# Transfer sizes and order, gather order and added products of zeros in a field-pair interaction kernel

## The chip, the cores and the metric

The kernel runs on the 8 cores of one Trainium2 chip. Each core computes 128 of the 1024 samples by itself, and nothing passes between cores. The metric is the device time of the slowest core, in microseconds (us). The profile shows one execution; its views are of the slowest core, core 0, unless another is named.

## The reference, cut to what matters

```python
e = jnp.stack([tbl_f[ids[:, f]] for f in range(40)], axis=1)   # (1024, 40, 128), gathered rows
row, col = pairs i < j of the 40 fields                         # 780 pairs
p, q = e[:, row, :], e[:, col, :]
z = jnp.einsum('bnd,end,bne->bn', p, kernel, q)                 # kernel (128, 780, 128)
h = jnp.concatenate([z, dense_ctx], axis=1)                     # (1024, 796)
h = jnp.maximum(h @ W_top1 + b_top1, 0.0)                       # 512 columns
h = jnp.maximum(h @ W_top2 + b_top2, 0.0)                       # 256 columns
y = h @ W_top3                                                  # 1 column
```

All of it is in float32. The 780 pair kernels of 128 x 128 are 51 MB, and each core reads all of them.

## The kernel before

**Units.** The 780 pairs are put in an order (`ordered_pairs`) in which a field j is first needed as late as possible, and cut into 195 units of 4 pairs, 128 x 512 floats of kernel each (256 KB). For a unit, TensorE multiplies the transposed rows xT of field j with the unit's kernel columns into one of 6 PSUM banks (`unit`, L480; the product is L504). Then either VectorE multiplies by the rows of the fields i and sums (L407), or VectorE multiplies (L400) and ScalarE sums (L381). The sums are columns of h.

Unit 30 and 31 further units (every eighth up to 86, every fourth from 94) are split: POOL (GpSimd) writes the kernel block as a rounded high part (L342) and the rest (L344), does the same with the transposed field (L328, L331), and TensorE takes three faster products (L500 to L502). POOL's work is one list in a fixed order (L348): gathers with the key `gathered_before`, parts of fields with the key `transposed_before + 1`, parts of a unit u with the key u - 9.

**Transfers.** SP issues the kernel transfers in order into a ring of 48 units (L286 to L293). `LOAD_SIZES` (L39) has eight of 2 units (512 KB), 22 of 8 units (2 MB) and three of 1 unit. Transfer l waits until transfer l - 2 has landed (L290), so two are in flight. A row of a transfer is the piece of one partition: 4 KB for 2 units, 16 KB for 8, and in memory one partition's row lies 390 KB behind the other's. Between them SP issues biases, dense_ctx and blocks of W1, from transfer `SMALL_AT` on.

**Gathers.** POOL fetches the rows of one field with one indirect DMA each (L320), 128 rows of 512 bytes. Fields 0 to 11 go out at once; from field 12 on a gather waits until a kernel transfer has landed (`gather_after`, L200; fields 12 to 14 wait for transfer 6), and stands in POOL's list behind other work (`GATHER_EVERY`, L162).

**Transposes.** Before given units TensorE transposes gathered fields (`fill_misc`, L441; L453) into one PSUM bank, and ScalarE copies them to xT (L367). Field 12 stands before unit 13, field 16 before unit 27. Blocks of h are transposed likewise (L460) for layer 1 (L475), the last one after the last unit; layer 2 (L531) and the output (L538) follow.

Of the kernel before, what the change touches and what calls it, by code (L numbers as in the profile page):

```python
# [28 lines left out]
PART = 128  # L29
FIELDS, EMBED, DENSE = 40, 128, 16  # L30
PAIRS = FIELDS * (FIELDS - 1) // 2
# [4 lines left out]
BLOCKS = -(-IN1 // PART)  # L36


LOAD_SIZES = [2] * 8 + [8] * ((UNITS - sum([2] * 8) - 3) // 8) + [1] * 3  # L39
RAW = 48  # L40
IN_FLIGHT = 2

RING = 6

# [1 line left out]
SPLITS = 4  # L46
SPLIT_LEAD = 9

GATHER_EVERY = 3
MISC_BANK, H1_BANK, Y_BANK = 6, 7, 0  # L50
L2_BANKS = (5, 4)
FIELD_SLOTS = 12


GATHERS_FIRST = 12
GATHERS_AFTER = (0, 0, 0, 0, 0, 0, 3, 3, 3, 3, 3, 2)


FIRST_FIELDS = 8
SMALL_AT, W2_AT = 9, 25  # L60
X_LEADS = {0: 1, 1: 3, 2: 4, 4: 6}
Z_LAG = 10
BLOCK_LAG = 4

# [78 lines left out]

def load_of(u):
    return max(l for l, (first, _) in enumerate(LOADS) if first <= u)

# [51 lines left out]
def gather_after(f):  # L200

    n = f - GATHERS_FIRST
    if n < 0:
        return None
    l = 0
    while n >= GATHERS_AFTER[min(l, len(GATHERS_AFTER) - 1)]:
        n -= GATHERS_AFTER[min(l, len(GATHERS_AFTER) - 1)]
        l += 1
    return l


def tower(nc, dense_ctx, ids, tables, kernels, W1, b1, W2, b2, W3, y):
    ctx = ExitStack()
    with ctx:
        def sb(name, shape, dt=F32):
            return ctx.enter_context(nc.sbuf_tensor(name, shape, dt))

        def sem(name):
            return ctx.enter_context(nc.semaphore(name))
# [18 lines left out]
        idx = sb("idx", [PART, FIELDS], I32)  # L238
        ident = sb("ident", [PART, PART])
        ones = sb("ones", [1, PART])  # L240
        psum = ctx.enter_context(nc.psum_tensor("psum", [PART, 8 * COLS], F32))

        ids_loaded = sem("ids_loaded")
# [4 lines left out]
        bias_loaded = sem("bias_loaded")  # L248
        w_loaded = sem("w_loaded")
        ident_ready = sem("ident_ready")  # L250
        misc_filled = sem("misc_filled")
        x_ready = sem("x_ready")
        x_high_ready = sem("x_high_ready")
# [20 lines left out]
        def raw_cols(u, start=0, stop=COLS):  # L274
            return k_raw[:, (u % RAW) * COLS + start:(u % RAW) * COLS + stop]
# [3 lines left out]
        @block.sync  # L279
        def _(sp):  # L280
            def load_w1(q):
                rows = min(PART, IN1 - q * PART)
                sp.dma_start(w1[0:rows, q, :], W1[q * PART:q * PART + rows, :]).then_inc(w1_loaded[q], 16)

            sp.dma_start(idx[:, :], ids).then_inc(ids_loaded, 16)
            for l, (u, n) in enumerate(LOADS):  # L286
                if u + n > RAW:

                    sp.wait_ge(dots_ready, u + n - RAW)
                if l >= IN_FLIGHT:  # L290
                    sp.wait_ge(k_loaded[l - IN_FLIGHT], 16)
                sp.dma_start(raw_cols(u, 0, n * COLS),  # L292
                             kernels[:, u * COLS:(u + n) * COLS]).then_inc(k_loaded[l], 16)  # L293
                if l == SMALL_AT:
                    sp.dma_start(bias1[:, :], b1).then_inc(bias_loaded, 16)
                    sp.dma_start(bias2[:, :], b2).then_inc(bias_loaded, 16)
                    sp.dma_start(h[:, 0:DENSE], dense_ctx).then_inc(dense_loaded, 16)
                if l >= SMALL_AT and (l - SMALL_AT) % 3 == 0 and (l - SMALL_AT) // 3 < BLOCKS:
                    load_w1((l - SMALL_AT) // 3)
                if l == W2_AT:  # L300
                    sp.dma_start(w2[:, :, :], W2.rearrange("(c p) n -> p c n", p=PART)).then_inc(w_loaded, 16)
                    sp.dma_start(w3[:, :], W3).then_inc(w_loaded, 16)
            sp.wait_ge(y_ready, 1)
            sp.dma_start(y, y_row[:, :]).then_inc(y_stored, 16)
            sp.wait_ge(y_stored, 16)

        @block.gpsimd
        def _(pool):
            nc.gpsimd.memset(ident[:, :], 0.0).then_inc(ident_ready, 1)
            nc.gpsimd.memset(ones[:, :], 1.0).then_inc(ident_ready, 1)  # L310
            pool.wait_ge(ident_ready, 2)
            nc.gpsimd.affine_select(out=ident[:, :], in_=ident[:, :], compare_op=ALU.not_equal, fill=1.0,
                                    base=0, pattern=[[-1, PART]], channel_multiplier=1).then_inc(ident_ready, 1)
            pool.wait_ge(ids_loaded, 16)

            def gather(f):
                c = gather_after(f)
                if c is not None and (f == GATHERS_FIRST or c > gather_after(f - 1)):
                    pool.wait_ge(k_loaded[c], 16)
                nc.gpsimd.indirect_dma_start(  # L320
                    x[:, f, :], None, tables[f],
                    bass.IndirectOffsetOnAxis(ap=idx[:, f:f + 1].bitcast(U32), axis=0)
                ).then_inc(gathered[f], 16)

            def parts_of_fields(g):
                f, fields = field_slot(GROUPS[g][0]), len(GROUPS[g])
                pool.wait_ge(x_ready, g + 1)
                nc.gpsimd.tensor_copy(xT_high[:, f:f + fields, :].rearrange("p f b -> p (f b)"),  # L328
                                      xT[:, f:f + fields, :].rearrange("p f b -> p (f b)")).then_inc(x_high_ready, 1)
                pool.wait_ge(x_high_ready, x_splits_through(g))  # L330
                nc.gpsimd.tensor_tensor(xT_low[:, f:f + fields, :].rearrange("p f b -> p (f b)"),  # L331
                                        xT[:, f:f + fields, :].rearrange("p f b -> p (f b)"),
                                        xT_high[:, f:f + fields, :].bitcast(F32).rearrange("p f b -> p (f b)"),
                                        ALU.subtract).then_inc(x_low_ready, 1)

            def parts_of_unit(n):
                u = SPLIT_UNITS[n]
                pool.wait_ge(k_loaded[load_of(u)], 16)
                if n >= SPLITS:

                    pool.wait_ge(dots_ready, SPLIT_UNITS[n - SPLITS] + 1)
                nc.gpsimd.tensor_copy(k_high[:, n % SPLITS, :], raw_cols(u)).then_inc(k_high_ready, 1)  # L342
                pool.wait_ge(k_high_ready, n + 1)
                nc.gpsimd.tensor_tensor(k_low[:, n % SPLITS, :], raw_cols(u),  # L344
                                        k_high[:, n % SPLITS, :].bitcast(F32), ALU.subtract).then_inc(k_low_ready, 1)


            work = sorted([(gathered_before(f), 0, f) for f in range(FIELDS)]  # L348
                          + [(transposed_before(g) + 1, 1, g) for g in range(len(GROUPS)) if x_is_split(g)]
                          + [(u - SPLIT_LEAD, 2, n) for n, u in enumerate(SPLIT_UNITS)])  # L350
            for _, kind, n in work:
                if kind == 0:
                    gather(n)
                elif kind == 1:
                    parts_of_fields(n)
                else:
                    parts_of_unit(n)
# [38 lines left out]
        def _(dve):  # L396
# [6 lines left out]
            def multiply_and_sum(u):  # L403
# [4 lines left out]
                                                          accum_out=h[:, DENSE + p:DENSE + p + 1])  # L408
                last.then_inc(dve_summed, 1)


            dve.wait_ge(gathered[0], 16)
            for u in range(UNITS):
# [19 lines left out]
        def _(pe):  # L433
# [36 lines left out]
            def layer1(q):  # L470
                rows = min(PART, IN1 - q * PART)
                pe.wait_ge(block_ready, q + 1)
                pe.wait_ge(w1_loaded[q], 16)
                for o in range(OUT1 // PART):
                    last = nc.tensor.matmul(bank_cols(H1_BANK, o * PART, (o + 1) * PART),  # L475
                                            w1[0:rows, q, o * PART:(o + 1) * PART], hT[0:rows, q % 2, :],
                                            start=False, stop=q == BLOCKS - 1, skip_group_check=True)
                last.then_inc(block_used if q < BLOCKS - 1 else h1_in_psum, 1)

            def unit(u):  # L480
# [24 lines left out]
                                                start=True, stop=True)  # L505
                last.then_inc(dots_ready, 1)

            pe.wait_ge(ident_ready, 3)
            for u in range(UNITS):
                for m, (before, kind, n) in enumerate(MISC):  # L510
                    if before == u:
                        fill_misc(m)
                for q in range(BLOCKS - 1):
                    if block_before(q) + BLOCK_LAG == u:
                        if q == 0:
                            open_sums()
                        layer1(q)
                unit(u)

            for q in range(BLOCKS - 1):  # L520
                if block_before(q) + BLOCK_LAG >= UNITS:
                    layer1(q)
            fill_misc(len(MISC) - 1)
            layer1(BLOCKS - 1)


            pe.wait_ge(w_loaded, 32)
# [53 lines left out]
```

## Time and profile before

| | us |
|---|---|
| median of the runs | 209.25 |
| runs | 209.04, 209.25, 235.24 |
| the profiled execution | 210.21 |
| its span on the slowest core | 208.2 |
| spans of the 8 cores | 202.0 to 208.2 |
| TensorE busy | 186.8 |
| VectorE busy | 161.2 |
| ScalarE busy | 141.9 |
| POOL busy | 111.8 |

The span runs from a core's first to its last instruction; the time of the execution is 2.0 us longer. The run of 235.24 is a disturbed one, which comparisons leave out. In the profile, PE is TensorE's products, PEld its weight loads, DVE VectorE, ACT ScalarE, and SPq the DMA queue that SP issues to. In a timeline a row is a run of equal instructions: start, length, engine and line, what is written and read, how many, and in brackets the idle time ahead and what ended it. A float32 product of TensorE shows as two records. PEclk is the granted clock as a share of 2.4 GHz.

### The profile page before, as it was taken

The numbers are of one execution on the slowest core, as the hardware profiler recorded it, in microseconds if no ns is written. First come the engines' busy times: TensorE is split into PE (matmuls) and PEld (weight loads), VectorE is DVE, ScalarE is ACT, GpSimd is POOL, SyncE is SP. The second block draws the span as 40 slices with busy tenths as digits, with TensorE's granted clock in tenths as the row PEclk, the third lists the DMA queues.
The fourth block names the chain that finished last, engine by engine and source line by source line (L and its number), as shares of the span: only waits on it lengthen the run. The fifth ranks groups of instructions, "written<-read, shape, count | busy, mean of one in ns | idle before, by whom it ended". The sixth has DMA issues, their size and how long they took to land.

```text
span 208.2 us, 3312 instructions; the slowest of 8 cores (202.0 to 208.2 us)
## 1 busy us (share of the span) xinstructions
PE 186.8 (90%) x606; PEld 102.6 (49%) x606; DVE 161.2 (77%) x776; ACT 141.9 (68%) x937; POOL 111.8 (54%) x133
## 2 busy tenths in 40 slices
PE   0159856999999999999999999999999999999976
PEld 0044413545345554555455555565645555555564
DVE  0008941699875999988999989998899998899951
ACT  2012360597884888977896979959888988788800
POOL 4773460073773888784857765297733696600000
PEclk9999995899999999999999999999999999999987
DMA  5899899999999999999999999999999999410000
GB/s 69 226 250 257 201 291 312 312 323 302 343 323 342 323 324 341 326 312 353 321 331 334 346 331 360 316 324 335 318 346 348 334 344 327 177 52 3 0 0 0
DMA packets 8065, 56.13 MB, mean 270 GB/s; under 512 B 1872, under 2 KB 2385, under 8 KB 5230
## 3 DMA queue, kind: packets, MB, share of 16 engines
q1 hardware_dynamic: 6766, 53.31, 78.4%
q0 software_dynamic: 1280, 2.62, 4.8%
q8 instruction: 5, 0.08, 0.2%
q14 instruction: 14, 0.11, 0.1%
HBM read 55.93 MB, written 0.00 MB: 269 GB/s over the span
## 4 chain that ended last, share of the span: by engine, by line
PE 79%; DMA 13%; issue 3%; ACT 3%; DVE 2%; SPq 0%; DVEq 0%
PE psum L504 60%; DMA k_raw<-kernels 8%; DMA x<-tbl,idx 5%; PE psum L502 4%; PE psum L501 4%; PE psum L500 4%; PE psum L475 3%; ACT psum L381 2%; PE psum L531 2%; PE psum L453 2%; DVE psum L407 1%; PE psum L460 1%; PE psum L467 1%; SPq L292 0%; PE psum L538 0%
## 5 line engine op out<-in xcount | busy, mean ns | idle before, releaser
L504 PE MATMUL psum<-k_raw,xT 128*128 128x512 f32 (+3 forms) x368 | 153.7, 557 | 0.0
L381 ACT ACTIVATE psum<-psum 128x128 f32<-128x128 f32 x452 | 118.4, 262 | 35.3 <-DVE psum L400 34.3
L407 DVE SCALAR_TENSOR_TENSOR psum<-psum,x 128x128 f32<-128x128 f32 x328 | 85.1, 325 | 35.0 <-PE psum L504 16.6
L504 PEld LDWEIGHTS psum<-k_raw,xT 128*128 128x128 f32 x368 | 66.9, 197 | 54.3 <-issue 45.5
L381 ACT ACTIVATION_READ_ACCUMULATOR psum<-psum 128x1 f32 x452 | 84.1, 186 | 0.0
L400 DVE TENSOR_TENSOR psum<-psum,x 128x512 f32<-128x512 f32 x113 | 79.7, 716 | 5.1 <-PE psum L504 4.1
L320 POOL DMA_INDIRECT x<-tbl,idx x40 | 38.5, 962 | 16.0 <-issue 7.8
L407 DVE DVE_READ_ACCUMULATOR psum<-psum,x 128x1 f32 x328 | 46.5, 142 | 0.0
L344 POOL TENSOR_TENSOR k_low<-k_raw,k_high 128x512 fp32r<-128x512 f32 x32 | 40.8, 1275 | 2.6
L342 POOL CAST k_high<-k_raw 128x512 fp32r<-128x512 f32 x32 | 19.6, 611 | 27.7 <-DMA k_raw<-kernels 27.4
L453 PE MATMUL psum<-ident,x 128*128 128x128 f32 x39 | 9.5, 304 | 17.5 <-DMA x<-tbl,idx 16.8
L500 PE MATMUL psum<-k_high,xT_high 128*128 128x512 f32 (+2 forms) x36 | 24.9, 691 | 0.1
L367 ACT ACTIVATE xT<-psum 128x128 f32<-128x128 f32 (+2 forms) x25 | 8.1, 325 | 20.1 <-PE psum L453 17.8
L453 PEld LDWEIGHTS psum<-ident,x 128*128 128x128 f32 x39 | 5.6, 149 | 25.5 <-issue 22.5
L328 POOL CAST xT_high<-xT 128x128 fp32r<-128x128 f32 (+2 forms) x11 | 4.6, 416 | 22.3 <-ACT xT L367 21.8
L502 PE MATMUL psum<-k_high,xT_low 128*128 128x512 f32 (+2 forms) x36 | 13.5, 375 | 0.0
L501 PE MATMUL psum<-k_low,xT_high 128*128 128x512 f32 (+2 forms) x36 | 13.4, 373 | 0.0
L500 PEld LDWEIGHTS psum<-k_high,xT_high 128*128 128x128 f32 x36 | 6.8, 190 | 8.1 <-issue 6.4
L501 PEld LDWEIGHTS psum<-k_low,xT_high 128*128 128x128 f32 x36 | 6.8, 190 | 6.7 <-issue 6.7
L331 POOL TENSOR_TENSOR xT_low<-xT,xT_high 128x128 fp32r<-128x128 f32 (+2 forms) x11 | 8.5, 777 | 0.9
L475 PEld LDWEIGHTS psum<-hT,w 128*128 128x128 f32 (+1 forms) x56 | 7.2, 191 | 2.9 <-issue 1.7
L475 PE MATMUL psum<-hT,w 128*128 128x128 f32 (+1 forms) x56 | 7.6, 278 | 0.4 <-ACT hT L373 0.4
(21 smaller groups left out, 25.7 us busy)
## 6 DMA issues: line engine op xcount, KB each, us to landing
k_raw<-kernels SPq DMA_DIRECT2D x22, 2048.0 KB, 13.6
k_raw<-kernels SPq DMA_DIRECT2D x8, 512.0 KB, 6.0
w<-W SPq DMA_DIRECT2D x6, 256.0 KB, 13.8
k_raw<-kernels SPq DMA_DIRECT2D x3, 256.0 KB, 3.2
x<-tbl,idx POOLq DMA_INDIRECT x40, 8.3
w<-W SPq DMA_DIRECT2D x1, 512.0 KB, 13.0
w<-W SPq DMA_DIRECT2D x1, 56.0 KB
idx<-ids SPq DMA_DIRECT2D x1, 20.0 KB, 2.2
```

The source lines that it names most:

```text
L320: nc.gpsimd.indirect_dma_start(x[:, f, :], None, tables[f], bass.IndirectOffsetOnAxis(ap=idx[:, f:f + 1].bitcast(U32), axis=0)).then_inc(g ...
L342: nc.gpsimd.tensor_copy(k_high[:, n % SPLITS, :], raw_cols(u)).then_inc(k_high_ready, 1)
L344: nc.gpsimd.tensor_tensor(k_low[:, n % SPLITS, :], raw_cols(u), k_high[:, n % SPLITS, :].bitcast(F32), ALU.subtract).then_inc(k_low_ready, 1)
L381: last = nc.scalar.activation(products, products, ACT.Copy, accum_out=h[:, DENSE + p:DENSE + p + 1])
L400: nc.vector.tensor_tensor(dots, dots, x[:, i:i + UNIT, :].rearrange("p n d -> p (n d)"), ALU.mult).then_inc(multiplied, 1)
L407: last = nc.vector.scalar_tensor_tensor(dots, dots, 1.0, x[:, i, :], ALU.mult, ALU.mult, accum_out=h[:, DENSE + p:DENSE + p + 1])
L453: last = nc.tensor.transpose(bank_cols(MISC_BANK, k * PART, (k + 1) * PART), x[:, f, :], ident[:, :])
L475: last = nc.tensor.matmul(bank_cols(H1_BANK, o * PART, (o + 1) * PART), w1[0:rows, q, o * PART:(o + 1) * PART], hT[0:rows, q % 2, :], star ...
L500: nc.tensor.matmul(out, xT_high[:, field_slot(j), :], high, start=True, stop=False)
L501: nc.tensor.matmul(out, xT_high[:, field_slot(j), :], low, start=False, stop=False)
L502: last = nc.tensor.matmul(out, xT_low[:, field_slot(j), :], high, start=False, stop=True)
L504: last = nc.tensor.matmul(out, xT[:, field_slot(j), :], raw_cols(u, start, stop), start=True, stop=True)
```

## The change

It has four parts. `LOAD_SIZES` becomes fourteen transfers of 2 units, one of 4, twenty of 8 and three of 1; the kernels are laid out in memory so that each transfer is one contiguous piece. The wait of a transfer becomes `last_before`: the first three go one at a time, and behind them up to three are in flight with at most 16 units, which is two of 8 units in the long run. Gathers get `GATHER_EVERY` 2 in place of 3; fields 12 and 13 wait for transfer 4, 14 and 15 for transfer 6, 16 and 17 for transfer 8, and later fields for none. In POOL's list the gathers of fields 21 to 24 thereby come between the parts of unit 30 and those of field 16, where fields 18 and 19 stood. `SMALL_AT`, `W2_AT` and the leads of the transposes of two and four fields move with it. TensorE gets products of zeros: 18 of 128 columns ahead of everything, 4 ahead of each of the transposes of fields 3, 4 and 5, one of 512 columns ahead of the last block's transpose, and one of 128 and one of 256 columns around the last layer 1 block. VectorE sets the zeros.

```diff
-LOAD_SIZES = [2] * 8 + [8] * ((UNITS - sum([2] * 8) - 3) // 8) + [1] * 3
+LOAD_SIZES = [2] * 14 + [4] + [8] * ((UNITS - sum([2] * 14 + [4]) - 3) // 8) + [1] * 3
 RAW = 48
-IN_FLIGHT = 2
+FLIGHT_UNITS, FLIGHT_LOADS = 16, 3
+
+SINGLE_LOADS = 3
...
-GATHER_EVERY = 3
+GATHER_EVERY, GATHER_FREE = 2, 18
...
+IDLE_BANK, IDLE_FIRST_BANK = 3, 5
+IDLE_FIRST, IDLE_GROUPS, IDLE_EACH = 18, 3, 4
...
-GATHERS_AFTER = (0, 0, 0, 0, 0, 0, 3, 3, 3, 3, 3, 2)
+GATHERS_AFTER = (0, 0, 0, 0, 2, 0, 2, 0, 2)
...
-SMALL_AT, W2_AT = 9, 25
-X_LEADS = {0: 1, 1: 3, 2: 4, 4: 6}
+SMALL_AT, W2_AT = 14, 29
+X_LEADS = {0: 1, 1: 3, 2: 5, 4: 9}
...
+def last_before(l):
+
+    first = l
+    while first and l >= SINGLE_LOADS and l - first + 1 < FLIGHT_LOADS and sum(LOAD_SIZES[first - 1:l + 1]) <= FLIGHT_UNITS:
+        first -= 1
+    return first - 1 if first else None
...
-                if l >= IN_FLIGHT:
-                    sp.wait_ge(k_loaded[l - IN_FLIGHT], 16)
-                sp.dma_start(raw_cols(u, 0, n * COLS),
-                             kernels[:, u * COLS:(u + n) * COLS]).then_inc(k_loaded[l], 16)
+                before = last_before(l)
+                if before is not None:
+                    sp.wait_ge(k_loaded[before], 16)
+                block = kernels[u * PART * COLS:(u + n) * PART * COLS].rearrange("(p c) -> p c", p=PART)
+                sp.dma_start(raw_cols(u, 0, n * COLS), block).then_inc(k_loaded[l], 16)
...
-                if c is not None and (f == GATHERS_FIRST or c > gather_after(f - 1)):
+                if c is not None and f < GATHER_FREE and (f == GATHERS_FIRST or c > gather_after(f - 1)):
                     pool.wait_ge(k_loaded[c], 16)
...
+            nc.vector.memset(zeros[:, 0:PART], 0.0).then_inc(zeros_ready, 1)
+            nc.vector.memset(zeros[:, PART:COLS], 0.0).then_inc(zeros_ready, 1)
...
+            def keep_busy(b, cols):
+
+                nc.tensor.matmul(bank_cols(b, 0, cols), zeros[:, 0:PART], zeros[:, 0:cols], start=True, stop=True)
+
+            pe.wait_ge(zeros_ready, 1)
+            for _ in range(IDLE_FIRST):
+                keep_busy(IDLE_FIRST_BANK, PART)
             pe.wait_ge(ident_ready, 3)
             for u in range(UNITS):
                 for m, (before, kind, n) in enumerate(MISC):
                     if before == u:
+                        if 0 < m <= IDLE_GROUPS:
+                            for _ in range(IDLE_EACH):
+                                keep_busy(IDLE_FIRST_BANK, PART)
                         fill_misc(m)
...
+            pe.wait_ge(zeros_ready, 2)
+            keep_busy(MISC_BANK, COLS)
             fill_misc(len(MISC) - 1)
+
+            keep_busy(IDLE_BANK, PART)
             layer1(BLOCKS - 1)
+            keep_busy(IDLE_BANK, 2 * PART)
...
-    kernels = give("kernels", np.asarray(inputs["L0_rec_kernel"])[:, order, :].reshape(EMBED, PAIRS * EMBED))
+    K = np.asarray(inputs["L0_rec_kernel"])[:, order, :].reshape(EMBED, UNITS, COLS)
+    kernels = give("kernels", np.concatenate([K[:, u:u + n, :].ravel() for u, n in LOADS]))
```

## Rows read from the trace of the kernel before

**Rows 1.** Spans and mean granted clock, of the slowest and the fastest core.

```profile
core 0: 208.2 us, clock 0.975
...
core 4: 202.0 us, clock 1.000
```

**Rows 2.** Stretches: their length, busy us by engine, PEclk, DMA share, GB/s.

```profile
15.60:20.80 5.20, 5.20 (x15) 2.48 (x15) 4.38 (x33) 1.11 (x4) 1.92 (x3) 1.00 0.92 258
26.00:31.20 5.20, 2.65 (x7) 0.86 (x5) 2.39 (x10) 3.66 (x25) 3.48 (x4) 1.00 0.91 288
31.20:36.40 5.20, 3.21 (x5) 1.64 (x6) 0.99 (x8) 0.28 (x1) 0.00 (x0) 0.50 0.99 314
```

**Rows 3.** The chain of waits: start, length, what (L504 x6 is three units).

```profile
23.20 9.86 DMA x<-tbl,idx
...
38.60 2.58 PE psum L504 x6
```

**Rows 4.** Timeline of TensorE, core 0.

```profile
9.80 0.66 PE L453 MATMUL psum<-ident,x 128*128 128x128 f32 x2 [9.80 <-DMA x<-tbl,idx]
...
13.57 1.93 PE L504 MATMUL psum<-k_raw,xT 128*128 128x128 f32 x6
...
25.90 2.75 PE L504 MATMUL psum<-k_raw,xT 128*128 128x512 f32 x6
33.20 0.45 PE L453 MATMUL psum<-ident,x 128*128 128x128 f32 x1 [4.55 <-DMA x<-tbl,idx]
33.44 5.05 PE L504 MATMUL psum<-k_raw,xT 128*128 128x512 f32 x10
...
51.10 0.47 PE L500 MATMUL psum<-k_high,xT_high 128*128 128x512 f32 x1
```

**Rows 5.** The stretch from unit 30 to the last unit, columns as in rows 2.

```profile
51.10:198.30 147.20, 146.69 (x475) 79.85 (x476) 132.98 (x621) 121.52 (x818) 89.01 (x102) 1.00 0.87 293
```

**Rows 6.** Timeline of TensorE on core 4: its first L500.

```profile
45.38 0.47 PE L500 MATMUL psum<-k_high,xT_high 128*128 128x512 f32 x1
```

**Rows 7.** Timeline of POOL: field 11's gather, then unit 30's and field 16's parts.

```profile
17.18 0.94 POOL L320 DMA_INDIRECT x<-tbl,idx  x1 [0.30 <-issue]
...
42.19 0.61 POOL L342 CAST k_high<-k_raw 128x512 fp32r<-128x512 f32 x1 [11.79 <-DMA k_raw<-kernels]
...
44.30 0.98 POOL L320 DMA_INDIRECT x<-tbl,idx  x1
45.58 0.94 POOL L320 DMA_INDIRECT x<-tbl,idx  x1 [0.30 <-issue]
50.02 0.29 POOL L328 CAST xT_high<-xT 128x128 fp32r<-128x128 f32 x1 [3.49 <-ACT xT L367]
```

**Rows 8.** Issue to landing, core 4: k_raw issued in 0:21, gathers in 3:18.

```profile
DMA to landing us min/median/max: 4.5/5.2/6.1
...
DMA to landing us min/median/max: 3.6/4.7/6.1
```

**Rows 9.** Timelines of TensorE: two rows of core 6, one of core 7.

```profile
32.55 0.45 PE L453 MATMUL psum<-ident,x 128*128 128x128 f32 x1 [3.00 <-DMA x<-tbl,idx]
32.79 3.43 PE L504 MATMUL psum<-k_raw,xT 128*128 128x512 f32 x4
...
29.71 2.82 PE L504 MATMUL psum<-k_raw,xT 128*128 128x512 f32 x10
```

**Rows 10.** DMA issues: the last three transfers, KB each, median us to landing.

```profile
k_raw<-kernels SPq DMA_DIRECT2D x3, 256.0 KB, 3.2
```

**Rows 11.** The page's GB/s in 40 slices of 5.2 us.

```profile
GB/s 69 226 250 257 201 291 312 312 323 302 343 323 342 323 324 341 326 312 353 321 331 334 346 331 360 316 324 335 318 346 348 334 344 327 177 52 3 0 0 0
```

**Rows 12.** Timeline of TensorE in the tail: two rows of core 0, one of core 4.

```profile
199.65 0.27 PE L460 MATMUL psum<-ident,h 128*28 128x128 f32 x1 [0.49 <-issue]
...
201.90 3.65 PE L531 MATMUL psum<-l1T,w 128*128 128x128 f32 x16 [0.48 <-DVE l1T L422]
...
197.18 2.02 PE L531 MATMUL psum<-l1T,w 128*128 128x128 f32 x16 [0.47 <-DVE l1T L422]
```

More of the change, by code:

```diff
@@ L240, in tower @@
         ones = sb("ones", [1, PART])
+        zeros = sb("zeros", [PART, COLS])
         psum = ctx.enter_context(nc.psum_tensor("psum", [PART, 8 * COLS], F32))
@@ L250, in tower @@
         ident_ready = sem("ident_ready")
+        zeros_ready = sem("zeros_ready")
         misc_filled = sem("misc_filled")
```

## The prediction

> **What bounds the kernel now.** I read the cores first [rows 1]: the slowest takes 208.2 us, the fastest 202.0, with one program. The stages of the slowest, core 0 [rows 2], show where it loses: between 26 and 36.4 us TensorE (PE) works 5.9 of 10.4 us, and then its granted clock falls to 0.50, which is 1.2 GHz of 2.4. The chain of waits [rows 3] names the cause: field 12's gather, held on POOL behind the seventh kernel transfer, goes out at 23.20 and takes 9.86 us.
>
> TensorE's timeline [rows 4] gives the marks that I count from. Unit 0's 512 columns take 1.93 us, at half clock; a unit at full clock takes 0.86 (three in 2.58 [rows 3]). Units 10 to 12 end at 28.65; 4.55 us of idleness follow, until field 12's transpose at 33.20. The first L500 product is unit 30, the first split one, at 51.10. From there to 198.3 TensorE is busy 146.7 of 147.2 us [rows 5]: whatever moves unit 30 moves the end one to one, unless something else becomes late. On the fastest core unit 30 starts at 45.38 [rows 6], which is 5.7 of the 6.2 us between the two spans. So the change is worth what it does to unit 30, plus the tail.
>
> **What sets unit 30 after the change.** It needs its kernel block, POOL's two parts of that block, and POOL's parts of field 16. Three things can be last.
>
> (a) TensorE's own work. Eighteen products of zeros run from about 1 us. One of 128 columns costs 0.22 us at full clock (0.86 / 4) and 0.48 at half (1.93 / 4): 4.0 to 8.7 us in all, over by 9.7, and the first field comes at 9.80 [rows 4]. So they cost nothing, and if they raise the clock, units 0 and 1 save about 1.1 us each; I take 1.7 together. The three groups of 4 (0.9 us each) stand between transposes that wait for gathers issued 1.25 us apart. Uncovered they would cost 2.7 us, which the idle time found under (c) would take up. Field 12 now waits for the fifth transfer and is issued 1.25 us behind field 11 (17.18 [rows 7]), at 18.4; beside 2-unit transfers gathers took 4.7 us [rows 8], beside 8-unit ones 9.86. It lands at about 23.2; TensorE asks at 28.65 - 1.7 = 27. That wait goes, and with it the half clock behind it, which cost units 13 to 15 another 2.2 us (ten records in 5.05 us on core 0 [rows 4], in 2.82 on core 7 [rows 9]). TensorE itself could start unit 30 at 51.10 - 4.55 - 2.2 - 1.7 = 42.6.
>
> (b) The block. Before, units 24 to 31 land as one 8-unit transfer at 42.1 on core 0 (POOL's first cast starts then [rows 7]). After, the first 32 units go as fourteen 512 KB transfers and one of 1 MB. The trace has no lone 512 KB: 256 KB with little beside it took 3.2 us [rows 10], 512 KB with another in flight at least 4.5 [rows 8]. I take 3.9: the first lands at 5.1, the second at 9.0 us. Then 28 units (7.34 MB) and 17 gathers of 64 KB (1.11 MB) must pass, 8.45 MB. The GB/s line [rows 11] has 250 and 257 in the slices of small transfers, two in flight, and 302 to 343 in those of large ones up to 62 us. Three in flight leave two behind the one that lands; at about 2 us each they cover the 2.4 us which the 3.2 us row has besides 0.8 us of data. So I take the large transfers' 319: 26.5 us, plus 2.4: the block lands at 9.0 + 2.4 + 26.5 = 37.9. Bounds: 250 gives 45.2, the line's highest, 360, gives 34.9. Contiguity itself I put at nothing, since no row shows it; it lies inside these bounds. The Trainium skill ("DMA: Bandwidth & Descriptors", on the anatomy of one DMA) fits 2.0 us plus bytes over 436 GB/s on the gpsimd path, an estimate of 3.2 us for a lone 512 KB; by it the second lands 1.4 us earlier, and the sum would be 204.3. The rows speak against it: here 3.2 us is what half that size takes.
>
> (c) POOL's queue behind that block. POOL waits for the block with the gathers of fields 21 to 24, and then the parts of field 16, queued behind it. Before, two gathers stood there, and the parts waited another 3.49 us for ScalarE; now, with GATHER_EVERY 2, four do, and ScalarE is long done. From [rows 7]: cast to first gather 2.11 us, three more at 1.28, the last one's 0.98, and from the parts' cast to the first L500 1.08: 2.11 + 3.84 + 0.98 + 1.08 = 8.0. Unit 30 starts at 37.9 + 0.05 + 8.0 = 45.95.
>
> So (c) decides: 5.15 us earlier than before, with TensorE idle about 3.3 us ahead of it. Idle stretches like this cost clock: 4.55 us on core 0 cost the 2.2 above; 3.00 us on core 6 cost 1.7 (two units in 3.43 us [rows 9]). I take the nearer, 1.7, with 0 and 2.2 as bounds.
>
> **What comes next.** SP's queue has the biases, dense_ctx and the first W1 block behind the 1 MB transfer now, so units 32 to 39 carry 2.1 + 0.26 + 0.3 MB (gathers): 8.3 us, at 46.2; TensorE gets there at 47.7. Unit 38's parts follow on POOL by a split, four gathers and two fields' parts, about 8.8 us, at 55.0; TensorE is there at 45.95 + 8 x 0.86 + transposes + 1.7, about 55. The first is covered by 1.5 us, the second by next to nothing, and up to 1 us may show. The gathers up to 39 leave earlier, load the stream by some 0.45 MB (1.4 us) more until 60 us, and are missing later.
>
> **The tail.** The 512-column product of zeros stands ahead of the last block's transpose: 0.86 us, of which 0.49 was idle [rows 12]: 0.4 lost. The 128- and 256-column ones (0.2 and 0.4 us) stand while ScalarE copies hT and in the 0.48 us ahead of layer 2 [rows 12]: 0.1 lost. Layer 2 took 3.65 us on core 0, where the clock fell, and 2.02 on core 4, where it held [rows 12]: 1.6 gained if it holds, 0 if not. Net -1.1. The memsets run on VectorE, which has nothing to do until the first unit's products.
>
> **The sum**, on the profiled execution: 208.2 - 5.15 + 1.7 - 1.1 = 203.65, plus 2.0 outside the span (210.21 against 208.2): 205.7. That execution lay 0.96 us above the median of the runs shown, 209.25; I don't take this off, since eight cores draw their own luck and the slowest counts. It is 1.7% under the median. About 2%, that is 205.1 and 213.4, is what a measurement of this kernel can tell from no change.
>
> **Rivals.**
> *More supply (B).* If three in flight with contiguous rows reach 360 GB/s, the block lands at 34.9, unit 30 starts at 42.95, and no idle time is left to cost clock: 208.2 - 8.15 - 1.1 + 2.0 = 201.0. For it: with two in flight a small transfer's wait for the next issue is bare. Against: only one slice of the line reaches 360.
>
> *Small transfers stay slow (C), the other side.* At 250 GB/s the DMA engines already show 0.92 busy [rows 2]; if that is real work, a third transfer in flight adds nothing. Block at 45.2, unit 30 at 53.25, 2.2 us of clock: 208.2 + 2.15 + 2.2 - 1.1 + 2.0 = 213.4. Below 285 GB/s (block at 41.0) the median of before is not beaten; from 250 down it is slower by 2%. Against: the same engines move 312 to 343 GB/s a little later. The Trainium skill speaks for this one (same page and section): half efficiency is reached only at about 860 KB, and these are 512 KB.
>
> *Contiguous blocks slow the stream (D).* Each 8-unit transfer now lies in one piece of 2 MB. At 6% less, 51 MB at 319 GB/s (160 us) take 9.6 us longer, and TensorE has the 1.5 us of cover above: 205.7 + 8.1 = 213.8; below 6% it stays within 2%. No row speaks for it.
>
> *The zeros don't hold the clock (E).* The change then doesn't do what it says: the tail's 1.6 us stay, 207.3.
>
> **Chances.** Forecast 0.47, with its own range 203.5 to 208 (0.18 of it under 205.1); B 0.22; C 0.21 (0.15 within 2%, 0.06 slower); D 0.05 (slower); E 0.05 (within 2%). Faster 0.40, within 2% 0.49, slower 0.11. The range, 200.8 to 211.0, leaves out the far end of B, C near 250 GB/s, and D.
>
> **What would show it.** Right: units 0 and 1 at about 1.0 us each, no wait for field 12, POOL's first cast at about 38, the first L500 8 us behind it with an idle gap ahead, layer 2 in 2.0 us. Wrong: the cast at 41 or later (C), or before 36 (B); an L500 less than 7 us behind the cast; waits for k_raw after 60 us (D); a layer 2 of over 3 us (E).

## The result, and the profile after

The changed kernel takes 214.62 us in the median of four runs (213.53 to 215.71), against 209.12 for the kernel before in the same session. The ratio is 1.0262, with a 95% interval of 1.0189 to 1.0335. It is slower by 2.6%; 205.7 was predicted, with 200.8 to 211.0 as the range. (Some executions come out 20 us or more longer, with cores of one die slow; all times and ratios here leave them out, and of e2 below that leaves a single time.)

The profiled execution took 214.05 us, with a span of 212.1. First the cores, as in [rows 1]: span and mean granted clock.

```profile
core 0: 210.1 us, clock 0.976
...
core 2: 205.8 us, clock 0.983
...
core 6: 212.1 us, clock 0.968
...
die 0 (median of its cores): 207.9 us, clock 0.979
die 1 (median of its cores): 209.9 us, clock 0.975
```

The slowest core is now on die 1, and so it was in all four runs. The page of core 6 gives, after the line of rates (it answers to [rows 11]), a chain with an entry that the chain of before does not have, time whose releaser is not visible ("another core or an unknown queue"; a timeline calls it "remote"):

```profile
GB/s 98 168 319 263 306 297 287 288 338 340 337 319 335 331 356 304 342 348 326 352 321 344 329 363 329 343 297 319 352 334 349 323 322 156 45 2 0 0 0 0
...
PE 79%; another core or an unknown queue 6%; POOL 5%; DMA 3%; ACT 2%; DVE 2%; issue 2%; DVEq 0%
```

TensorE's timeline shows where. The columns are start, length, what, count, and in brackets the idle time ahead and its releaser. Line 528 is the products of zeros, 471 the transposes, 522 the unit products; [rows 4] are the same view of before. Core 2 first, which is on the die that does well:

```profile
1.06 5.72 PE L528 MATMUL psum<-zeros 128*128 128x128 f32 x36 [1.06 <-DVE zeros L427]
...
11.54 1.04 PE L522 MATMUL psum<-k_raw,xT 128*128 128x128 f32 x6
...
15.24 0.30 PE L471 MATMUL psum<-ident,x 128*128 128x128 f32 x1 [1.76 <-DMA x<-tbl,idx]
15.38 1.02 PE L522 MATMUL psum<-k_raw,xT 128*128 128x512 f32 x2
17.33 0.30 PE L471 MATMUL psum<-ident,x 128*128 128x128 f32 x1 [0.93 <-DMA x<-tbl,idx]
17.47 1.73 PE L522 MATMUL psum<-k_raw,xT 128*128 128x512 f32 x2
...
19.20 1.92 PE L522 MATMUL psum<-k_raw,xT 128*128 128x512 f32 x2
```

Units 0 and 1 run at full clock (1.04 and 1.02 us). Behind the two short idle times the clock falls all the same, and units 2 and 3 take 1.73 and 1.92 us. Now core 6:

```profile
14.63 1.06 PE L528 MATMUL psum<-zeros 128*128 128x128 f32 x8
15.54 0.33 PE L471 MATMUL psum<-ident,x 128*128 128x128 f32 x1
15.71 1.02 PE L522 MATMUL psum<-k_raw,xT 128*128 128x512 f32 x2
26.26 0.48 PE L471 MATMUL psum<-ident,x 128*128 128x128 f32 x1 [9.52 <-ACT xT L383]
26.52 1.91 PE L522 MATMUL psum<-k_raw,xT 128*128 128x512 f32 x2
```

TensorE stands still for 9.5 us, waiting for ScalarE, which should copy the transposed field. ScalarE on core 6:

```profile
15.21 0.28 ACT L383 ACTIVATE xT<-psum 128x128 f32<-128x128 f32 x1 [3.25 <-remote]
25.93 0.28 ACT L383 ACTIVATE xT<-psum 128x128 f32<-128x128 f32 x1 [10.44 <-remote]
```

The copy of 25.93 needs the transpose of 15.54, done at 15.9: ten microseconds lie between the end of one engine's work and the other engine's start. ScalarE is not the late one, as the trace has the semaphore that the transpose raises at 25.90. VectorE's first sum, on unit 0's product of 13.37 to 14.8, starts at 20.98, also released by "remote". All four cores of die 1 have this: unit 2 starts there at 24.2 to 26.5 us, on die 0 at 16.6 to 18.5. The first split unit then starts at 52.0 to 55.5 on die 1.

A measure of this standstill, used below, is the late copy: of ScalarE's first seven copies, the largest time from the end of the transpose to the start of its copy. It is 0.04 us on every core of die 0, and 6.5 to 10.0 us on die 1.

Die 0 has POOL's chain. On core 0 [rows 7 for before] four gathers (L336) now stand between unit 30's parts and field 16's:

```profile
43.16 0.61 POOL L358 CAST k_high<-k_raw 128x512 fp32r<-128x512 f32 x1 [7.79 <-DMA k_raw<-kernels]
...
45.26 0.98 POOL L336 DMA_INDIRECT x<-tbl,idx  x1
...
49.04 0.94 POOL L336 DMA_INDIRECT x<-tbl,idx  x1 [0.30 <-issue]
49.98 0.31 POOL L344 CAST xT_high<-xT 128x128 fp32r<-128x128 f32 x1
```

TensorE of the same core: unit 30 (three products, L518 to L520), units 31 to 34, units 35 and 36, and unit 38:

```profile
51.07 0.76 PE L518 MATMUL psum<-k_high,xT_high 128*128 128x512 f32 x1 [4.38 <-POOL xT_low L347]
...
52.70 5.75 PE L522 MATMUL psum<-k_raw,xT 128*128 128x512 f32 x8
...
58.39 1.88 PE L522 MATMUL psum<-k_raw,xT 128*128 128x512 f32 x4
...
61.86 0.47 PE L518 MATMUL psum<-k_high,xT_high 128*128 128x512 f32 x1
```

In the kernel before, the same core has these rows for units 31 to 34 and unit 38:

```profile
51.98 3.60 PE L504 MATMUL psum<-k_raw,xT 128*128 128x512 f32 x8
...
59.00 0.47 PE L500 MATMUL psum<-k_high,xT_high 128*128 128x512 f32 x1
```

Four units take 5.75 us behind 4.38 us of idleness, partly at half clock, and 3.60 us without it; units 35 and 36 take 1.88, at full clock again. In the tail layer 2 takes 2.02 us on core 0, where it took 3.65 [rows 12]:

```profile
204.96 2.02 PE L565 MATMUL psum<-l1T,w 128*128 128x128 f32 x16
```

### The profile page after: what moved, and what is told of

Same layout as the page of the kernel before. It is cut to its first block, busy times and chain, and to the rows that moved or that the text cites. A ratio compares the mean times of both kernels' runs of the same rounds, so it can differ in the third digit from the quotient of the medians.

```text
span 212.1 us, 3455 instructions; the slowest of 8 cores (205.8 to 212.1 us)
## 1 busy us (share of the span) xinstructions
PE 194.3 (92%) x672; PEld 109.7 (52%) x672; DVE 162.0 (76%) x778; ACT 142.1 (67%) x937; POOL 111.3 (52%) x133
## 4 chain that ended last, share of the span: by engine, by line
PE 79%; another core or an unknown queue 6%; POOL 5%; DMA 3%; ACT 2%; DVE 2%; issue 2%; DVEq 0%
PE psum L522 60%; PE psum L520 4%; PE psum L518 4%; PE psum L519 3%; PE psum L493 3%; POOL x L336 3%; PE psum L471 2%; ACT psum L397 2%; DMA x<-tbl,idx 2%; PE psum L528 1%; DVE psum L423 1%; DMA idx<-ids 1%; PE psum L565 1%; POOL xT_low L347 1%
## 5 line engine op out<-in xcount | busy, mean ns | idle before, releaser
L522 PEld LDWEIGHTS psum<-k_raw,xT 128*128 128x128 f32 x368 | 65.8, 194 | 53.4 <-issue 44.4
L336 POOL DMA_INDIRECT x<-tbl,idx x40 | 38.2, 956 | 15.7 <-issue 9.3
L518 PE MATMUL psum<-k_high,xT_high 128*128 128x512 f32 (+2 forms) x36 | 25.2, 699 | 0.5 <-POOL xT_low L347 0.3
L344 POOL CAST xT_high<-xT 128x128 fp32r<-128x128 f32 (+2 forms) x11 | 4.6, 420 | 36.7 <-ACT xT L383 36.7
L520 PE MATMUL psum<-k_high,xT_low 128*128 128x512 f32 (+2 forms) x36 | 13.5, 376 | 0.0
L528 PE MATMUL psum<-zeros 128*128 128x128 f32 (+2 forms) x66 | 11.8, 338 | 1.1 <-DVE zeros L427 1.1
L518 PEld LDWEIGHTS psum<-k_high,xT_high 128*128 128x128 f32 x36 | 6.8, 190 | 8.8 <-issue 6.0
L528 PEld LDWEIGHTS psum<-zeros 128*128 128x128 f32 x66 | 10.2, 239 | 1.3 <-DVE zeros L427 1.1
```

The lines of the kernel that those rows point to most:

```text
L336: nc.gpsimd.indirect_dma_start(x[:, f, :], None, tables[f], bass.IndirectOffsetOnAxis(ap=idx[:, f:f + 1].bitcast(U32), axis=0)).then_inc(g ...
L518: nc.tensor.matmul(out, xT_high[:, field_slot(j), :], high, start=True, stop=False)
L520: last = nc.tensor.matmul(out, xT_low[:, field_slot(j), :], high, start=False, stop=True)
L522: last = nc.tensor.matmul(out, xT[:, field_slot(j), :], raw_cols(u, start, stop), start=True, stop=True)
L528: nc.tensor.matmul(bank_cols(b, 0, cols), zeros[:, 0:PART], zeros[:, 0:cols], start=True, stop=True)
```

## Experiments

Two theories for the standstill: the products of zeros bring it (S), or three transfers in flight and their layout do (T).

**e1: no products of zeros.** In the changed kernel:

```diff
-IDLE_FIRST, IDLE_GROUPS, IDLE_EACH = 18, 3, 4
+IDLE_FIRST, IDLE_GROUPS, IDLE_EACH = 0, 0, 0
-            keep_busy(MISC_BANK, COLS)   # and the other two of the tail
```

> The changed kernel without any product of zeros; everything else stays. Theory S (the dense products at the start delay TensorE's signals on one die, which stalls units 1 and 2 there for 7 to 10 us): the stall goes, unit 2 starts at 16 to 19 us on all eight cores, the first split unit at 48 to 51 us on all of them, and the slowest core is the one with the latest POOL chain: 209 to 211 us, since units 0 and 1 lose 1 to 2 us to the half clock and the tail about 1 us. Theory T (three transfers in flight, or the contiguous layout, cause the stall): unit 2 stays at 24 to 26 us on the cores of one die, and the time is 214 to 217 us.

212.51 us, ratio 1.0209 (1.0121 to 1.0297), above the 209 to 211 of S. Unit 2 starts at 16.9 to 19.7 us on all eight cores, as S says, and the late copy is 2.3 us on core 3 and 0.04 on the others. The slowest core, 7, now has POOL's chain, as expected: cast at 43.11, first split product at 50.93.

```profile
50.93 0.76 PE L518 MATMUL psum<-k_high,xT_high 128*128 128x512 f32 x1 [4.06 <-POOL xT_low L347]
```

**e2: the products of zeros alone**, in the kernel before.

```diff
+IDLE_FIRST, IDLE_GROUPS, IDLE_EACH = 18, 3, 4   # with keep_busy and its calls
```

> The kernel before with all products of zeros added and nothing else. S: one die shows units 1 and 2 late by 7 to 10 us with ScalarE and VectorE waiting for TensorE's signals; its field 12 wait hides a part of it, so 211 to 216 us. T: no stall; units 0 and 1 run at full clock, about 1.7 us earlier, which the wait for field 12 takes up again, and the tail saves about 1 us: 207.5 to 209.5 us.

212.53 us, a single time. Die 1 ran as the prediction had wanted it (spans 203.2 to 204.8), die 0 stalled (205.4 to 209.0, late copies of 2.2 to 6.5 us). Core 6, then core 3, both behind the third group of zeros:

```profile
15.08 1.06 PE L516 MATMUL psum<-zeros 128*128 128x128 f32 x8
15.98 0.27 PE L459 MATMUL psum<-ident,x 128*128 128x128 f32 x1
16.09 1.02 PE L510 MATMUL psum<-k_raw,xT 128*128 128x512 f32 x2
...
14.98 1.06 PE L516 MATMUL psum<-zeros 128*128 128x128 f32 x8
21.05 0.47 PE L459 MATMUL psum<-ident,x 128*128 128x128 f32 x1 [5.02 <-ACT xT L371]
21.32 1.91 PE L510 MATMUL psum<-k_raw,xT 128*128 128x512 f32 x2
```

So the zeros suffice; neither the flight nor the layout is needed. (e8 will show that the zeros are not needed either.)

**e3: one gather every three units again**, the zeros kept.

```diff
-GATHER_EVERY, GATHER_FREE = 2, 18
+GATHER_EVERY, GATHER_FREE = 3, 18
```

> The changed kernel with one gather every three units on POOL as before, so that two gathers fewer (2 x 1.28 us) stand ahead of field 16's parts. On a core that the stall does not reach, the time from POOL's first cast of the high part to the first split product falls from 7.8 to 5.3 us, and the idle time of TensorE ahead of it by as much. If the slowest core is set by the stall at the start (S or T), the time stays at 213 to 215 us; if it is set by POOL's chain, it falls to 211 to 212 us.

215.33 us in the median (213.43 to 216.76). The standstill, here on die 0 with late copies up to 10.2 us, sets the end. On core 6, which it spares, the first split product comes 5.44 us behind the cast (POOL's row, then TensorE's) instead of 7.9: the chain shortened as expected.

```profile
41.30 0.61 POOL L358 CAST k_high<-k_raw 128x512 fp32r<-128x512 f32 x1 [9.96 <-DMA k_raw<-kernels]
...
46.74 0.47 PE L518 MATMUL psum<-k_high,xT_high 128*128 128x512 f32 x1 [1.35 <-POOL xT_low L347]
```

**e4: blocks laid out as before** in the changed kernel.

```diff
-                sp.dma_start(raw_cols(u, 0, n * COLS), block)
+                sp.dma_start(raw_cols(u, 0, n * COLS), kernels[:, u * COLS:(u + n) * COLS])
```

> The changed kernel with the kernel blocks laid out as before, each partition's row far from the next. If contiguity is worth nothing, landings and time stay within 1% (212.5 to 216.5 us). If contiguous blocks help, the first 32 units land later than 40 to 43 us and the time rises by as much; if they hurt (the stall at 14 to 26 us comes with them), the stall goes and the time is 209 to 211 us.

215.3 us, ratio 1.0273 (1.0238 to 1.0308). The standstill stays, with late copies up to 10.5 us, so the layout does not cause it. POOL's first casts come 0.6 us later than in the changed kernel, on average over the cores (42.0 against 41.4); what the layout is worth in time can't be seen beside the standstill (e14 can).

**e5: fewer and wider products of zeros**; **e6: the first 18 without the groups.**

```diff
-IDLE_FIRST, IDLE_GROUPS, IDLE_EACH = 18, 3, 4
+IDLE_FIRST, IDLE_GROUPS, IDLE_EACH = 5, 3, 1    # e5, each of 512 columns
+IDLE_FIRST, IDLE_GROUPS, IDLE_EACH = 18, 0, 0   # e6
```

> The changed kernel with its early products of zeros made wide: 5 products of 512 columns in place of the 18 of 128, and one of 512 in place of each 4 of 128; nearly the same columns, a third of the instructions. If the number of short instructions delays TensorE's signals, the stall of units 1 and 2 on one die goes, the units start at 16 to 19 us on all cores, and the time is about 210 to 212 us, as without zeros or 1 to 2 us less. If the work itself does it, the stall of 6 to 10 us stays and the time is 213 to 216 us.

> The changed kernel with the first 18 products of zeros and those of the tail, but without the three groups between the first transposes. If the first 18 alone cause the stall, one die still starts unit 2 at 23 to 28 us and the time is 213 to 216 us. If it takes the groups, which stand where the signals of the first transposes are waited for, unit 2 starts at 16 to 19 us everywhere and the time is 210.5 to 212.5 us.

e5: 213.69 us, ratio 1.0203 (1.0137 to 1.027). Neither expectation holds cleanly: three cores of die 0 have no or a shorter standstill, and core 3 one of 5.8 us (late copy 6.3). A third of the instructions gave a weaker standstill in this execution, not none; by the times the two kernels can't be told apart. e6: 210.73 in one run, 215.4 to 216.3 in three. Unit 2 starts at 16.2 to 20.1 us on all cores, but on core 3 TensorE stands still behind it, in several waits, and unit 13 starts at 41.6: neither expectation, and the groups are not needed for a standstill.

**e7: both causes away**, e1 and e3 together.

> The changed kernel without products of zeros and with one gather every three units on POOL, as before. Two causes taken away together: the stall, and two gathers (2.56 us) ahead of field 16's parts. If POOL's chain sets unit 30 on the slowest core, as it did in the run without zeros (cast at 43.1, first split product at 50.9), it now starts 5.4 us behind the cast, at 48.4 or earlier, and the time is 209 to 210 us, level with the kernel before. If TensorE's half clock at the start is what sets it, the time stays at 211.5 to 212.5 us.

209.64 us, ratio 1.0013 (0.997 to 1.0055). The whole loss is in these two parts: the late copy is 0.04 us on all cores, and unit 30 starts at 45.2 to 47.7 us. What is left of the change, without the tail's zeros, gains nothing, though (why is said under the cover of units 32 to 39).

**e8: the early gathers alone**, in the kernel before; **e12: the same with contiguous blocks.**

```diff
-GATHERS_AFTER = (0, 0, 0, 0, 0, 0, 3, 3, 3, 3, 3, 2)
+GATHERS_AFTER = (0, 0, 0, 0, 2, 0, 2, 2, 3, 3, 3, 2)
```

> The kernel before with one part of the change alone: fields 12 to 17 gathered by twos, behind the fifth, seventh and eighth transfer instead of by threes behind the seventh and eighth. The wait for field 12 (4.55 us on core 0, 3 us on core 6) should go, POOL's chain should be 5.4 us from the first cast to the first split product as ScalarE is no longer late, and with the block landing at 42 us unit 30 starts at 47.5 on the slowest cores instead of 51.1: 205.5 to 207.5 us. If earlier gathers delay the kernel blocks by as much, the block lands at 44 or later and the time stays at 208.5 to 210 us.

> The kernel before with the early gathers alone, as in the run that stalled one die at 19 to 25 us, and now also with the contiguous layout of the kernel blocks. If the strided rows took part in that stall, unit 13 starts at 28 to 30 us on all cores and the time falls from 213.4 to 208 to 209.5 us. If the layout is worth nothing, the stall and 212.5 to 214 us stay.

e8: 212.73 to 213.96 us, a miss: slower, with no product of zeros in it, and with late copies up to 6.7 us on die 0. Where the standstill did not come, TensorE was where I had it: on cores 4 to 7 unit 13 starts at 27.8 to 29.3 us. On core 1, of the other die:

```profile
24.95 0.48 PE L453 MATMUL psum<-ident,x 128*128 128x128 f32 x1 [4.63 <-issue]
```

and unit 13 starts at 38.0 there. e12: 210.75 us in the median, between its two expectations; one die is still late (unit 13 at 32 to 38, late copies up to 7.4 us). So it takes no product of zeros to have the standstill; what zeros and earlier gathers have in common there is not shown.

**e10: 120 small memsets on VectorE** at the start of e7, which no one waits for.

```diff
+            for c in range(120):
+                nc.vector.memset(dense[:, c:c + 1], 0.0)
```

> The changed kernel without products of zeros and with one gather every three units, plus 120 memsets of 128 x 1 on VectorE at the start, into a tile that nothing reads; VectorE has nothing to do until 14 us. As many records as the products of zeros and their weight loads gave. If what delays TensorE's signals on one die is the density of instructions on any engine, units 1 to 13 come late by 4 us or more on that die and the time is 212 to 216 us. If it is TensorE's own work, nothing changes: 209 to 210.5 us.

211.38 us, between the two expectations; ratio 1.006 (1.0012 to 1.0108), against 1.0013 (0.997 to 1.0055) for e7 in another session. The standstill is back on die 1, with unit 13 at 36.1 to 38.8 us on cores 5 to 7 and late copies up to 5.2 us, with TensorE's program as in e7. That the memsets brought it is not shown: the two intervals overlap, and e9 below, without memsets, has one core (5) with unit 13 at 36.7 and a late copy of 3.9 us. VectorE's timeline does show that not TensorE alone is held up. Core 0, then core 6, the same 120 instructions, none of which waits:

```profile
0.81 1.64 DVE L429 MEMSET dense<- 128x1 f32 x57 [0.81 <-PEq L587]
2.83 1.81 DVE L429 MEMSET dense<- 128x1 f32 x63 [0.38 <-issue]
4.64 0.17 DVE L430 MEMSET zeros<- 128x128 f32 x1
...
2.84 0.97 DVE L429 MEMSET dense<- 128x1 f32 x33 [0.39 <-issue]
4.07 0.18 DVE L429 MEMSET dense<- 128x1 f32 x11 [0.26 <-issue]
4.92 0.16 DVE L429 MEMSET dense<- 128x1 f32 x9 [0.67 <-issue]
5.77 0.12 DVE L429 MEMSET dense<- 128x1 f32 x8 [0.69 <-issue]
6.64 0.06 DVE L429 MEMSET dense<- 128x1 f32 x1 [0.74 <-issue]
7.49 0.06 DVE L429 MEMSET dense<- 128x1 f32 x1 [0.79 <-issue]
```

All eight cores have one gap of 0.4 us behind the 57th, and those of die 0 no other. All of die 1 get further gaps of up to 0.8 us from the 90th to 109th on. VectorE is thus slowed in a dense burst, on the die where TensorE's signals come late; what the two share is not shown.

**e11: two transfers in flight, none alone**, in e7.

```diff
-FLIGHT_UNITS, FLIGHT_LOADS = 16, 3
-SINGLE_LOADS = 3
+FLIGHT_UNITS, FLIGHT_LOADS = 16, 2
+SINGLE_LOADS = 0
```

> The changed kernel without products of zeros and with one gather every three units, and its transfers again two in flight from the start, none alone. If lone first transfers and three in flight bring the first 32 units earlier (the prediction's step b), the block of units 28 to 31 now lands 1 to 3 us later than the 39.4 to 43.1 us seen, and the time rises to 210.5 to 212 us. If the rate of 2-unit transfers does not depend on it (rival C), the block lands within 1 us of that, unit 1 starts earlier since the second transfer lands at 8 to 9 us instead of 10, and the time is 208.5 to 210 us.

213.54 and 213.74 us. POOL's first cast, which starts as the block of units 28 to 31 lands, comes at 42.1 to 45.8 us, on average 44.3 against 40.1 in e7 (and 40.4 in e9, in the same session as e11). So three in flight and the lone first ones, taken together, do bring 4 us, more than either expectation had. Its latest:

```profile
45.83 0.61 POOL L358 CAST k_high<-k_raw 128x512 fp32r<-128x512 f32 x1 [15.39 <-DMA k_raw<-kernels]
```

**e9 and e15: e7 with the tail's three products of zeros.**

> The changed kernel without its early products of zeros, with one gather every three units on POOL, and with the three products of zeros of the tail: what the earlier runs leave as useful. Against the run without any zeros (209.6 us) the tail should take 9.0 us behind the last product on every core instead of 8.9 to 11.0, since layer 2 stays at full clock (2.0 us instead of 3.75) and 0.5 us are added: 208 to 209 us. If the tail products also delay signals on one die, 210 us or more.

> The best version so far once more, beside the two others on the same chip: a ratio of 0.993 to 0.998 if its gain is real.

208.67 us, ratio 0.9954 (0.9926 to 0.9982), and again 208.69, 0.9964 (0.9937 to 0.9991). This is the best version, faster than the kernel before by 0.4%, small but clear of noise in both sessions, and than the changed kernel by 2.9%, by the two ratios. Without the tail's zeros (e7, core 5) layer 2 fell to half clock:

```profile
200.54 3.75 PE L561 MATMUL psum<-l1T,w 128*128 128x128 f32 x16 [0.47 <-DVE l1T L440]
```

On the slowest core of e15, units 32 and 38 show what is late next:

```profile
51.64 2.81 PE L522 MATMUL psum<-k_raw,xT 128*128 128x512 f32 x6 [2.15 <-DMA k_raw<-kernels]
...
58.91 0.47 PE L518 MATMUL psum<-k_high,xT_high 128*128 128x512 f32 x1 [0.93 <-POOL xT_low L347]
```

**e13: the kernel before with the tail's zeros**; **e14: e9 with the blocks laid out as before.**

> The kernel before with the three products of zeros of the tail and nothing else. If the tail is all that the change brings, layer 2 takes 2.0 us on every core and the time is 1 us lower, a ratio near 0.995, as in the version of the changed kernel that was best so far (0.9954). If the earlier unit 30 of that version counts too (47.7 at the latest instead of 51.1 us), this one stays above it: 0.997 to 1.0.

> The best version so far (no early products of zeros, one gather every three units, the tail's products kept) with the kernel blocks laid out as before. If the layout is worth nothing, its ratio lies within 0.3% of that version's, taken in this call. If strided rows make the stall at the start likelier, one die starts unit 13 at 34 us or later and the ratio is 1.005 or more.

e13: 209.05 us, ratio 0.9984 (0.994 to 1.0027): not told apart from no change, nor from e15. e14: 210.33 us, 1.0039 (0.9999 to 1.0079), 1.6 us above e15 in the same session, with intervals that do not meet. So contiguous blocks are worth 1.6 us here. Their blocks land earlier: first casts come at 40.3 us on average in e15 and at 42.7 in e14, though that is one profiled execution each, and e4 against the changed kernel gave 0.6.

## Why the prediction was wrong

**The sum, with measured terms.** On core 0, on which the prediction counted, POOL's cast comes at 43.16 instead of 37.95 and unit 30 starts at 51.07 instead of the forecast 45.95 (+5.1). From unit 30 to unit 38 it is 10.79 us instead of 7.90, so the clock cost 2.9 and not 1.7 (+1.2). Behind the last product 8.99 us pass instead of 9.95, a gain of 0.96 where 1.1 was forecast (+0.1). 203.65 + 5.1 + 1.2 + 0.1 = 210.1, its span. Core 6, which stood still, takes 2.0 us more. So of the 8.4 us between the forecast span and the measured 212.1, the block of step (b) has 5.2, the clock 1.2, and the standstill 2.0. Without the standstill the kernel would still not have beaten the one before, as core 0's span and e1 show.

**The standstill had no term.** The sum for core 6, by the trace: unit 30 at 55.53 instead of 51.10 (+4.43); 8.34 us from unit 30 to unit 38 where before took 7.90 (+0.44); 8.99 us behind the last product instead of 9.95 (-0.96). 208.2 + 4.43 + 0.44 - 0.96 = 212.1, its span. Step (a) put the eighteen products and the groups at no cost because TensorE had nothing else to do, and on core 2 that held: the eighteen were over by 6.8 us, the groups hid, units 0 and 1 took 1.04 and 1.02. What failed is the notion that products of zeros cost nothing but TensorE's own time. None of the four rivals had it. e1 and e2 show that the zeros bring the standstill, e8 and e12 that early gathers without a product of zeros bring one too. That instructions of another engine do is not shown, as e10 and e9 lie too close.

**(a), the clock.** Raised as hoped, it fell again, on core 2 at 17.5 us behind 1.76 and 0.93 us of waits for gathers, so the 1.7 us were partly given back. Field 12's wait went, as said. TensorE was ready for unit 30 at 46.7 us on core 0 and not at 42.6; that did not decide, as POOL was later still.

**(b), the block, was mis-sized,** and is the largest part of the miss. 37.9 us was forecast. It lands at 39.7 to 43.2 us in the changed kernel, at 43.1 on core 0, and at 39.4 to 43.1 in e1; before it did so at 42.19 on core 0 [rows 7]. On core 0 the second transfer landed at 10.45 us instead of 9.0. From there the 8.45 MB took 30.3 us instead of 26.5, once the 2.4 us are taken off: about 280 GB/s. That is rival C in part: its 250 GB/s were too few, the 319 too many. The lone first transfer took 4.3 us on core 2 and 5.1 on core 0, above the 3.9 taken and further above the 3.2 estimated by the Trainium skill ("DMA: Bandwidth & Descriptors", on the anatomy of one DMA); gathers ran beside it.

The way of issuing is worth 4.2 us of landing (e11 against e7) and contiguity 1.6 us of time (e14 against e15), yet the block lands about when it did before, at 40.1 us on average in e7 and 40.7 in the kernel before. By subtraction the small transfers themselves lose about what these two win; no run has them alone, so this is not shown. "Contiguity itself I put at nothing" was wrong, and rival D had its sign wrong.

**(c), POOL's chain, was right:** 8.0 us from cast to first split product, measured 7.9, 7.8, 7.9 and 7.8 on die 0, with 4.38 us of idleness on core 0. It was correctly called the decider for every core that the standstill spares, and e3 shows the two gathers at 2.5 us (5.44). But its clock cost, 1.7 us with 2.2 as the bound, was 2.9, as said. With the true terms the sum holds for e1's slowest core too: unit 30 at 50.93 (-0.17), +3.0 for the clock (10.90 us to unit 38), 8.9 us of tail (-1.0): 210.0, and its span was 210.0.

**The cover of units 32 to 39** was put at 1.5 us, and up to 1 us was to show. Where unit 30 is early, this is what takes the gain. On e15's slowest core unit 30 starts at 47.59 (-3.5), but 11.32 us pass to unit 38 instead of 7.90 (+3.4), with 2.15 us of waiting for the block of units 32 to 39 and 0.93 for POOL's parts of unit 38; only the tail is left as a gain (9.0 us, -0.9): 207.2, its span. On e7's slowest core it is -3.57 for unit 30, +1.94 to unit 38 and +1.01 in the tail: 207.6, its span. This is why e7 is about level with the kernel before.

**The tail was right as a mechanism:** layer 2 takes 2.02 us on all eight cores, so rival E was wrong there, and core 0 has 0.96 us of the 1.1 forecast. In the kernel's time the gain is not clear of noise: e9 against e7 gives 0.9954 - 1.0013 = -0.6%, or 1.2 us, with intervals that overlap, and e13 0.9984 beside 1.

## What to carry to other kernels

Work put on an idle engine is not free until it is measured: here products that wait for nothing delayed the signals that other engines waited for. So add such work only where the clock is worth it (here the tail, not the start). Where a block's arrival sets the end, cost the transfer sizes, the number in flight and the layout each by itself, and price the block behind it, which took the gain as soon as the first one was early. And of what stands in an in-order queue behind a wait, count every instruction: four gathers were worth 5 us of chain, and cutting two of them gave back most of the loss that was not the standstill.

## What the runs showed that was not expected

On one die of the two, TensorE's signals come late early in the kernel. In each of the 17 profiled executions one die, and one alone, lacks most records of its early transfers: on core 6 of the changed kernel 7 of 41 transfers issued before 35 us have a landing, on core 2 40 of 42. On the other die the late copy is 0.04 us on every core, in all 17. On the die with the gaps in its records it is up to 10.0 to 10.5 us in the changed kernel, e3 and e4, 6.3 to 7.4 in e2, e5, e8 and e12, 1.3 to 5.2 in e1, e6, e9, e10, e11, e13 and the kernel before (2.6), and 0.04 in e7, e14 and e15. So the kernel before had a small standstill of this kind already. The die is 1 in the changed kernel and in e9 to e12, and 0 in the others.

What holds the signals back is open. Loading of code is not it: on core 6 the trace has no packet of that kind from the start of the kernel to 35.4 us, long behind the standstill. The Trainium skill ("NOTIFIC — the notification-queue block", on overflow) states that the record path, when full inside, holds the producers back rather than lose a record there. e10's 120 memsets, all recorded but spaced on die 1, agree with that; the missing landings show that records are lost all the same, and where is not known. No run here is free of recording, so whether the kernel would stand still without it is open.
